# Two small matmul groups of a transformer block's loop moved between steps: the turns of the sum, and the second pair of values and queries

### Which function is being tuned?

```python
h = take(tok_w, x, axis=0)                                # 16 x 128 x 128
n = layernorm(h)
Q, K, V = n @ Wq.T, n @ Wk.T, n @ Wv.T
dist = maximum(q_sq[:, :, None] + k_sq[:, None, :] - 2 * Q @ K.T, 0)
h = h + softmax(-dist / (2 * lam**2)) @ V                 # lam = max(exp(log_lambda), 0.001)
n = layernorm(h).reshape(-1, 128)
hid = gelu(einsum('nd,edh->neh', n, w1) + b1)             # 8 experts
y = einsum('neh,ehd->ned', hid, w2) + b2
h = h + einsum('ned,ne->nd', y, leaf_probs(n))            # depth 3: 8 leaves
```

### Which lines change?

The turns of the sum go from behind the down matmuls of step 1 to behind the up matmuls of step 2, right ahead of the norm's turns. The values and queries of the second pair of sequences go from behind the down matmuls of step 4 to ahead of the scores in step 5. ScalarE squares the second pair's queries in step 5 in place of 4, and copies its values behind the softmax of step 6. VectorE takes the minima of the scores ahead of the sums of the query squares; before, they came behind them.

```diff
 # ScalarE, the loop
-                        if s == 4:
+                        if s == 5:
                             query_squares(*c.pairs[1])
-                            values(*c.pairs[1])
                         if s == 6:
                             softmax(c)
+                            values(*c.pairs[1])
...
 # VectorE
-            def shifts(c):
+            def score_minima(c):
                 bs = batch_rows(c)
                 dve.wait_ge(cross_done, c.turn)
                 dve.tensor_reduce(dmin[:, bs], c.score_bank[:, 0:c.nb * S].rearrange("p (b m) -> p b m", b=c.nb),
                                   AX.X, ALU.min).then_inc(dmin_ready, 1)
+
+            def shifts(c):
+                bs = batch_rows(c)
                 dve.wait_ge(dmin_ready, c.turn)
...
                         if s == 5:
+                            score_minima(c)
                             query_norms(c)
                             shifts(c)
...
 # TensorE, the loop
                     if s == 1 and g > 0:
                         leaf_turn(g)
+                    if s == 2 and g > 0:
+                        sum_turn(g - 1)
                     if c:
                         if s == 2:
                             norm_turn(0, c)
...
                         if s == 5:
+                            values_queries(*c.pairs[1])
                             scores(c)
...
                         down(g, s)
...
-                    if s == 1 and g > 0:
-                        sum_turn(g - 1)
                     if c:
-                        if s == 4:
-                            values_queries(*c.pairs[1])
                         if s == 12:
                             norm_turn(1, c)
```

More of the change, by code:

```diff
@@ L771, in _ @@
             query_norms(first)
+            score_minima(first)
             shifts(first)
@@ L775, in _ @@
             query_norms(second)
+            score_minima(second)
             shifts(second)
```

### What does the profiler show before the change?

The page is one execution under the profiler, slowest core; times in us unless marked ns, Lnnn a source line. Parts: engine busy times, 40 slices in busy tenths (PEclk is TensorE's granted clock), DMA queues, the critical chain, the costliest instruction groups (busy, mean ns, idle before and its releaser), DMA issues.

```text
span 231.2 us, 3080 instructions
## 1 busy us (share of the span) xinstructions
PE 215.9 (93%) x1045; PEld 176.8 (76%) x1045; DVE 177.5 (77%) x324; ACT 167.3 (72%) x253; POOL 95.6 (41%) x74
## 2 busy tenths in 40 slices
PE   0898868999999998999999998999999999999995
PEld 0776746788868886788888886788888888888885
DVE  3567788789798598667799698767898685899644
ACT  2089895978868776978788776968788778765950
POOL 4756409496958523022248723012245220222220
PEclk9999997999999999999999999999999999999999
DMA  1299337000000002800000004800000004700001
GB/s 34 56 306 373 93 72 296 0 3 0 0 0 23 26 0 78 333 4 1 0 1 23 26 0 140 271 3 0 0 0 1 3 0 169 244 0 3 0 0 45
DMA packets 11438, 15.18 MB, mean 66 GB/s; under 512 B 1360, under 2 KB 8095, under 8 KB 11423
## 3 DMA queue, kind: packets, MB, share of 16 engines
q1 hardware_dynamic: 10446, 13.80, 18.0%
q0 software_dynamic: 512, 1.05, 1.7%
q10 hardware_dynamic: 464, 0.14, 0.2%
HBM read 13.87 MB, written 1.11 MB: 65 GB/s over the span
## 4 chain that ended last, share of the span: by engine, by line
PE 78%; DVE 9%; POOL 6%; ACT 3%; issue 2%; DMA 1%; POOLq 0%; ACTq 0%
PE hid L941 11%; PE hid L946 11%; PE hid L942 11%; PE y L981 11%; PE y L982 10%; PE y L986 10%; DVE g_lo L705 3%; POOL acc L401 2%; POOL h L378 2%; PE pa L890 2%; PE hid L992 2%; PE pa L874 2%; PE y L976 1%; PE pa L899 1%; PE pa L881 1%
## 5 line engine op out<-in xcount | busy, mean ns | idle before, releaser
L515 ACT ACTIVATE g_full<-hid,small_t 128x512 f32<-128x512 f32 x120 | 80.6, 689 | 35.1 <-PE hid L946 31.8
L705 DVE TENSOR_TENSOR g_lo<-g_full,g_hi 128x1024 fp32r<-128x1024 f32 x60 | 81.6, 1361 | 20.1 <-ACT g_hi L525 19.3
L401 POOL TENSOR_TENSOR acc<-acc,part 128x512 f32<-128x512 f32 x26 | 39.6, 1523 | 86.2 <-DVE part L715 86.2
L941 PE MATMUL hid<-x_hi,w_hi 128*128 128x512 f32 (+1 forms) x132 | 53.3, 404 | 3.6 <-POOL w_lo L394 2.8
L946 PE MATMUL hid<-x_lo,w_hi 128*128 128x512 f32 (+1 forms) x132 | 51.0, 390 | 0.0
L942 PE MATMUL hid<-x_hi,w_lo 128*128 128x512 f32 (+1 forms) x132 | 50.9, 386 | 0.0
L981 PE MATMUL y<-g_hi,w_hi 128*128 128x512 f32 x120 | 48.8, 407 | 0.0
L982 PE MATMUL y<-g_hi,w_lo 128*128 128x512 f32 x120 | 46.9, 391 | 0.0
L525 ACT ACTIVATE g_hi<-g_full 128x1024 fp32r<-128x1024 f32 x39 | 41.3, 1060 | 1.1
L986 PE MATMUL y<-g_lo,w_hi 128*128 128x512 f32 x120 | 37.1, 391 | 0.0
L941 PEld LDWEIGHTS hid<-x_hi,w_hi 128*128 128x128 f32 x132 | 25.0, 189 | 9.4 <-POOL w_lo L394 3.2
(11 more groups left out here) (120 smaller groups left out, 209.3 us busy)
## 6 DMA issues: line engine op xcount, KB each, us to landing
leaf_bc<-leaf_scratch SPq DMA_DIRECT2D x16, 512.0 KB, 5.6
w_raw<-in_L_ffn_w_dram SPq DMA_DIRECT2D x16, 256.0 KB, 6.2
out_dram<-h SPq DMA_DIRECT2D x3, 256.0 KB, 6.7
h<-in_L_tok_w_dram,ids_cols POOLq DMA_INDIRECT x16, 3.1
out_dram<-h SPq DMA_DIRECT2D x2, 64.0 KB, 1.5
out_dram<-h ACTq DMA_DIRECT2D x2, 64.0 KB, 1.6
wv_rows<-in_L_attn_Wv_dram SPq DMA_DIRECT2D x1, 64.0 KB
b_bc<-in_L_ffn_b_dram SPq DMA_DIRECT2D x1, 64.0 KB, 6.5
```

Source lines behind the costliest of these rows:

```text
L401: nc.gpsimd.tensor_tensor(acc[:, :], acc[:, :], part[:, e % 2, :], ALU.add).then_inc(added, 1)
L515: last = nc.scalar.activation(to[:, t * N:(t + 1) * N], hid[u % 2][:, t * N:(t + 1) * N], ACT.Gelu, bias=b1_t(e, kp * UT + t))
L705: dve.tensor_tensor(g_lo[:, u % HS, :], g_full[:, u % 2, :], g_hi[:, u % HS, :].bitcast(f32), ALU.subtract).then_inc(g_lo_done, 1)
L941: mm(dst, w_hi, x_hi[:, toks], start=True, stop=False)
```

### How fast was the old version?

| what | value |
|---|---|
| time, median of 3 runs | 233.21 us (231.6 to 234.77) |
| the profiled execution's own time, and its span | 233.02 us, 231.2 us |
| TensorE matmul busy | 215.9 us (93%) |
| VectorE, ScalarE, GpSimd busy | 77%, 72%, 41% |
| the chain that ended last | TensorE 78%, VectorE 9%, GpSimd 6%, ScalarE 3% |
| granted TensorE clock over the span, mean | 0.993 |
| gelu of half a unit (L515, ScalarE), mean | 689 ns |
| rounding of a unit (L525, ScalarE), mean | 1060 ns |
| low rest of a unit (L705, VectorE), mean | 1361 ns |

### What was predicted before the run?

TensorE, busy 93% of the span, was taken to bound the kernel; 1.6 us for the wait and 0.6 us for fewer returns, 2.2 us off 233.2, gave 231.0 us, range 229.3 to 233.2.

### Faster or slower?

The edit saved 0.93% of the run time.

The kernel after the change takes 231.16 us (median; 229.38 to 232.73) against 233.15 us before, a ratio of 0.9907 with a 95% interval of 0.9878 to 0.9937; the ratio is formed from the single executions and is not the quotient of the two medians. Executions of either kernel come at mean granted clocks of about 1.00, 0.993 and 0.985, some 1.5 us apart; both profiled ones are at 0.993, with spans of 231.2 and 229.3 us, so their traces can be laid side by side.

What follows compares the result with a forecast made beforehand.

Steps and rivals of the forecast that it cites:

- The wait falls away: At the sum's turns in passes g = 1 and 2, TensorE's wait for GpSimd's last add goes, together 1.6 us.
- Fewer returns from small to wide matmuls: Merged groups of small matmuls on TensorE save about 0.09 us in two passes, 0.14 us in three, together 0.6 us.
- No new wait at the norm's turns: In step 2, the norm's input is ready at 141.69, matmuls ahead reach about 141.8; room only about 0.1 us.
- The moved work of ScalarE and VectorE keeps off the path: Later squares, shifts and value copies cost nothing on the path; if squares and copy held up units 7 to 9, 235.1 us.

### Why the prediction held, and where its sum did not

The main cause is one wait. In two of the four passes TensorE, the engine that bounds the loop, stood still at the turns of the sum until GpSimd had made the last add of the pass before; the change puts six up matmuls (1.36 us) in front of those turns, and the wait is gone. Shortening that add to 8 of 512 columns, which leaves most of the last expert's part out of the sum, with every instruction at its old place, made the two passes 1.02 and 1.03 us shorter; the change made them 1.02 and 1.00 us shorter, and moving the sum's turns alone 1.01 and 0.98 us.

The last two wide matmuls ahead of the wait in pass g = 2, and the sum's turns of pass g = 3, which wait for nothing, stand so in the trace before (start us, us, engine, line):

```profile
139.47 0.61 PE L986 MATMUL y<-g_lo,w_hi 128*128 128x512 f32 x2
...
191.54 0.60 PE L1002 MATMUL pa<-ident,acc 128*128 128x128 f32 x4
191.90 0.48 PE L941 MATMUL hid<-x_hi,w_hi 128*128 128x512 f32 x1
```

- *The wait falls away: right, its size too small.* The prediction took the 0.80 us that the list of waits names, 1.6 us for both. The removed waits were worth 2.0 us. The listed idle time begins at the end of the last two wide matmuls, 140.08 us. In an unbroken run the distance from one wide matmul to the next is 0.23 us, not the duration of 0.39 us, so the next matmul would have started at 139.93 us (139.47 + 0.46). From there to the start of the turns at 140.88 us the wait was 0.95 us. The turns also took 0.41 us to the next start behind the wait, and 0.36 us in a run (191.54 to 191.90).
- *Fewer returns from small to wide matmuls, 0.6 us: wrong.* This is the step that failed. Of it, 0.42 us was for the second pair's values and queries in three passes; with that part alone two of the passes were 0.04 and 0.03 us shorter and the time was unchanged (ratio 1.0014, 0.9974 to 1.0055). The extra time sits at the end of those four matmuls in both orders: 0.65 us to the scores in place of 0.51 us plus 0.14 us at the wide matmul behind them. For the sum's turns beside the norm's, 0.09 us a pass was expected and about 0.05 us measured where nothing is waited for.
- *No new wait at the norm's turns: not quite.* After the change their input ended at 140.75 us and they started at 140.80 us, 0.47 us behind the start of the sum's turns, against 0.43 us in the same order with the add shortened; with 0.41 in place of 0.36 us to the next start, that is 0.09 us. The passes as a whole differ by 0.06 and 0.07 us (50.62 us both, against 50.56 and 50.55 us). The room was as narrow as the prediction said, and it went the other way. The sum's turns fill most of the time until that input is ready, as the prediction reckoned. What it did not see is that the add holds up this input too: with the sum's turns put behind the down matmuls instead, the norm's turns stood waiting for it, and half the gain was gone (51.14 and 51.11 us a pass against 50.62 us); with the add shortened as well, the passes took 50.60 and 50.61 us.
- *The moved work of ScalarE and VectorE keeps off the path: right.* After the change no wait of TensorE for either was added to the list, and the stretch from g = 0 to g = 1, where the squares, the copies and the minima moved as well, is 57.10 us both times.

The errors of size have opposite signs: 0.4 us too little for the wait, about 0.4 us too much for the returns, and 0.1 to 0.2 us left out at the norm's turns. That the forecast of 231.0 us lies so close to the measured 231.16 us is in part luck.

### What carries over to other kernels?

When the engine that bounds a loop waits for a slower one, put work that is already ready in front of the wait, and then look for the next thing that the same late producer holds up: here the add delayed both the sum's turns and, through VectorE, the input of the norm's turns. Read the worth of a wait from the start that the next instruction would have had, not from the idle time that the list shows. A price for a switch between kinds of matmul, taken from the distance behind a group, is not a saving until the same group has been seen followed by another small one.

### What did the runs show of the hardware?

By their durations, GpSimd's add and some of VectorE's operations ran one behind the other, not side by side. The lines of the kernel before, pass g = 2:

```profile
138.48 1.22 DVE L705 TENSOR_TENSOR g_lo<-g_full,g_hi 128x1024 fp32r<-128x1024 f32 x1
...
138.64 2.19 POOL L401 TENSOR_TENSOR acc<-acc,part 128x512 f32<-128x512 f32 x1 [1.71 <-DVE part L715]
```

The add starts while VectorE forms a low rest, ends 1.13 us behind it (139.70 to 140.83), and takes 2.19 us, where the median of the 26 adds is 1.3 us. Over 8 columns it still took 1.12 us beside the low rest, and 0.21 us where it stood alone (pass g = 3 of the run with the short add and the sum's turns beside the norm's):

```profile
186.78 0.21 POOL L402 TENSOR_TENSOR acc<-acc,part 128x8 f32<-128x8 f32 x1 [4.65 <-DVE part L716]
```

So most of that 1.12 us was waiting for VectorE. In turn the normalizing, which started before the end of the add, took 2.08 us behind the full one and 1.11 to 1.12 us behind the short one. The Trainium skill, "SBUF — State Buffer", section "Who interferes with whom", says that the two engines share a pair of ports, that this pair is locked by one of them at a time, and that an operation of VectorE with two inputs in SBUF, as the low rest has, contends with a GpSimd instruction that reads SBUF. Of VectorE's modes that use both ports it says that whoever issues first gets the pair for the whole instruction and "the other **fully blocks** (not throttle)"; it names `tensor_scalar`, which does the normalizing, among the operations that can enter such a mode when their operands meet its conditions. The durations above, 1.12 us against 0.21 us for the add of 8 columns and 2.08 us against 1.11 us for the normalizing, agree with it. That the ports are what is held was not tried apart from the durations.
